# The VectorE operations of a pass over all nodes, cut into pieces of 384 elements a partition

### Which function is being tuned?

```python
h = jnp.maximum(_layernorm(x, axis=-1), 0.0)
x = x + _L0_gnn_ref(h, edge_index, ...)   # segment sum of msg * att, + h @ root_weight + bias
h = jnp.maximum(_layernorm(x, axis=-1), 0.0)
x = x + _L1_gnn_ref(h, edge_index, ...)   # maximum(segment_max(v, col), h)
h = jnp.maximum(_layernorm(x, axis=-1), 0.0)
x = x + _L2_gnn_ref(h, ...)               # relu(h_new): 0 where a node has no edge
h = jnp.maximum(_layernorm(x, axis=-1), 0.0)
x = x + _L3_gnn_ref(h, edge_index, ...)   # GCN convolution, then squared differences over edges
```

### What was edited?

Every two-input operation of `AllNodes` on VectorE that covers 24 nodes a partition (768 elements, or 1536 or 3072 where two or four slots of a node are taken) becomes 2, 4 or 8 instructions of 384 elements. The reductions stay whole. The waits between the steps stay where they were: the last piece of a step signals for all.

```diff
-            s.done(nc.vector.tensor_tensor(S[:, :, :, 0:F], S[:, :, :, 0:F], rep(self.share[:, :, :], F), ALU.mult))
-            s.sync()
-            s.done(nc.vector.tensor_tensor(self.num[:, :, :, :], S[:, :, 0:2, 0:F], S[:, :, 2:4, 0:F], ALU.add))
+            s.done(self.in_parts(8, lambda b: nc.vector.tensor_tensor(
+                S[:, b, :, 0:F], S[:, b, :, 0:F], rep(self.share[:, b, :], F), ALU.mult)))
+            s.sync()
+            s.done(self.in_parts(4, lambda b: nc.vector.tensor_tensor(
+                self.num[:, b, :, :], S[:, b, 0:2, 0:F], S[:, b, 2:4, 0:F], ALU.add)))
...
-            s.done(nc.vector.tensor_tensor(A[:, :, 0:2, 0:F], A[:, :, 0:2, 0:F], A[:, :, 2:4, 0:F], ALU.max))
-            s.sync()
-            s.done(nc.vector.tensor_tensor(acc[0][:, :, :], A[:, :, 0, 0:F], A[:, :, 1, 0:F], ALU.max))
+            s.done(self.in_parts(4, lambda b: nc.vector.tensor_tensor(
+                A[:, b, 0:2, 0:F], A[:, b, 0:2, 0:F], A[:, b, 2:4, 0:F], ALU.max)))
+            s.sync()
+            s.done(self.in_parts(2, lambda b: nc.vector.tensor_tensor(
+                acc[0][:, b, :], A[:, b, 0, 0:F], A[:, b, 1, 0:F], ALU.max)))
...
+    def in_parts(self, n, op):
+
+        for k in range(n):
+            last = op(slice(KB * k // n, KB * (k + 1) // n))
+        return last
```

More of the change, by code:

```diff
@@ L1606, in vector @@
             s.sync()
-            nc.vector.scalar_tensor_tensor(self.diff[:, :, :], X[:, :, :], float(F), rep(self.total[:, :], F),
-                                           ALU.mult, ALU.subtract).then_inc(self.centred, 1)
+            self.in_parts(2, lambda b: nc.vector.scalar_tensor_tensor(
+                self.diff[:, b, :], X[:, b, :], float(F), rep(self.total[:, b], F),
+                ALU.mult, ALU.subtract)).then_inc(self.centred, 1)
             dve.wait_ge(self.fade_ready, c + 1)
@@ L1621, in vector @@
         elif stage == 1:
-            s.done(nc.vector.tensor_tensor(S[:, :, :, 0:F], S[:, :, :, 0:F], rep(self.share[:, :, :], F), ALU.mult))
+            s.done(self.in_parts(8, lambda b: nc.vector.tensor_tensor(
+                S[:, b, :, 0:F], S[:, b, :, 0:F], rep(self.share[:, b, :], F), ALU.mult)))
             s.sync()
-            s.done(nc.vector.tensor_tensor(self.num[:, :, :, :], S[:, :, 0:2, 0:F], S[:, :, 2:4, 0:F], ALU.add))
+            s.done(self.in_parts(4, lambda b: nc.vector.tensor_tensor(
+                self.num[:, b, :, :], S[:, b, 0:2, 0:F], S[:, b, 2:4, 0:F], ALU.add)))
             s.sync()
-            s.done(nc.vector.tensor_tensor(acc[0][:, :, :], self.num[:, :, 0, :], self.num[:, :, 1, :], ALU.add))
-            s.done(nc.vector.tensor_tensor(acc[1][:, :, :], X[:, :, :], along(M.bias0[:, :], KB), ALU.add))
+            s.done(self.in_parts(2, lambda b: nc.vector.tensor_tensor(
+                acc[0][:, b, :], self.num[:, b, 0, :], self.num[:, b, 1, :], ALU.add)))
+            s.done(self.in_parts(2, lambda b: nc.vector.tensor_tensor(
+                acc[1][:, b, :], X[:, b, :], along(M.bias0[:, :], KB // 2), ALU.add)))
             s.sync()
-            nc.vector.tensor_tensor(self.Y_in(), acc[0][:, :, :], acc[1][:, :, :], ALU.add).then_inc(self.xs_used, 1)
+            self.in_parts(2, lambda b: nc.vector.tensor_tensor(
+                self.Y_in()[:, b, :], acc[0][:, b, :], acc[1][:, b, :], ALU.add)).then_inc(self.xs_used, 1)
             dve.wait_ge(self.rooted, 2 * c + 1)
@@ L1640, in vector @@
             s.sync()
-            s.done(nc.vector.tensor_tensor(acc[1][:, :, :], self.Y_in(), acc[0][:, :, :], ALU.add))
+            s.done(self.in_parts(2, lambda b: nc.vector.tensor_tensor(
+                acc[1][:, b, :], self.Y_in()[:, b, :], acc[0][:, b, :], ALU.add)))
             s.sync()
@@ L1644, in vector @@
             s.sync()
-            nc.vector.scalar_tensor_tensor(self.diff[:, :, :], acc[1][:, :, :], float(F), rep(self.total[:, :], F),
-                                           ALU.mult, ALU.subtract).then_inc(self.centred, 1)
+            self.in_parts(2, lambda b: nc.vector.scalar_tensor_tensor(
+                self.diff[:, b, :], acc[1][:, b, :], float(F), rep(self.total[:, b], F),
+                ALU.mult, ALU.subtract)).then_inc(self.centred, 1)
         else:
@@ L1657, in vector @@
             dve.wait_ge(self.h1_ready, c + 1)
-            s.done(nc.vector.tensor_tensor(self.num[:, :, 0, :], self.h[:, :, :], rep(self.rstd[:, :], F), ALU.mult))
+            s.done(self.in_parts(2, lambda b: nc.vector.tensor_tensor(
+                self.num[:, b, 0, :], self.h[:, b, :], rep(self.rstd[:, b], F), ALU.mult)))
             s.sync()
-            s.done(nc.vector.tensor_tensor(self.num[:, :, 1, :], self.num[:, :, 0, :], acc[0][:, :, :], ALU.max))
+            s.done(self.in_parts(2, lambda b: nc.vector.tensor_tensor(
+                self.num[:, b, 1, :], self.num[:, b, 0, :], acc[0][:, b, :], ALU.max)))
             s.sync()
-            s.done(nc.vector.tensor_tensor(acc[0][:, :, :], self.num[:, :, 1, :], acc[1][:, :, :], ALU.add))
+            s.done(self.in_parts(2, lambda b: nc.vector.tensor_tensor(
+                acc[0][:, b, :], self.num[:, b, 1, :], acc[1][:, b, :], ALU.add)))
             s.sync()
@@ L1665, in vector @@
             wait(dve, self.stored, 16 * c)
-            nc.vector.scalar_tensor_tensor(self.Y[:, :, :], R[:, :, 0, 0:F], 0.0, acc[0][:, :, :], ALU.max, ALU.add).then_inc(self.done, 1)
+            self.in_parts(2, lambda b: nc.vector.scalar_tensor_tensor(
+                self.Y[:, b, :], R[:, b, 0, 0:F], 0.0, acc[0][:, b, :], ALU.max, ALU.add)).then_inc(self.done, 1)
             dve.wait_ge(self.done, c + 1)
```

### Where does the old version spend its time?

How to read it: one execution, slowest core, us unless ns; L and a number is a source line. 1 busy time by engine, 2 the same in 40 slices (tenths; PEclk the granted TensorE clock), 3 DMA queues, 4 the chain that set the end, 5 groups by cost and what they waited for, 6 DMA issues and landing times. The chain is left out here.

```text
span 5031.1 us, 31801 instructions
## 1 busy us (share of the span) xinstructions
PE 1897.7 (38%) x6434; PEld 1290.7 (26%) x6434; DVE 3158.5 (63%) x8218; ACT 1211.5 (24%) x2584; POOL 3704.8 (74%) x3172
## 2 busy tenths in 40 slices
PE   1366555661222222226666664333333222222220
PEld 0133322331111111113333332332232122222210
DVE  3477777884555555547666665776775566666665
ACT  0123222331222222212222222222221222222212
POOL 7577777446777777767777776777777788888864
PEclk7677788885555555556666666555555555555555
DMA  7622222223333333323333333455554444444448
GB/s 302 233 78 78 78 81 85 84 62 98 100 99 97 95 98 99 100 62 66 63 64 64 63 64 58 119 131 134 115 117 91 101 114 101 107 110 98 98 89 322
DMA packets 395774, 530.10 MB, mean 105 GB/s; under 512 B 248521, under 2 KB 281210, under 8 KB 380858
## 3 DMA queue, kind: packets, MB, share of 16 engines
q1 hardware_dynamic: 108458, 283.02, 16.3%
q0 software_dynamic: 166208, 97.04, 15.1%
q10 hardware_dynamic: 120912, 148.02, 9.2%
HBM read 337.20 MB, written 190.62 MB: 105 GB/s over the span
## 5 line engine op out<-in xcount | busy, mean ns | idle before, releaser
L1243 POOL DMA_INDIRECT sums<-e_part,sum_at x392 | 675.2, 1722 | 202.4 <-issue 110.4
L1218 PE MATMUL e_psV<-e_V,e_same 128*128 128x33 f32 x1176 | 288.2, 358 | 715.0 <-ACT e_part L1938 454.3
L1218 PEld LDWEIGHTS e_psV<-e_V,e_same 128*128 128x128 f32 x1176 | 262.3, 287 | 776.1 <-issue 750.7
L1243 POOL DMA_INDIRECT square_sums<-e_part,square_at x196 | 384.5, 1962 | 80.7 <-issue 57.3
L1377 PE MATMUL e_psB<-e_WB,e_hT 128*128 128x512 f32 x392 | 325.9, 928 | 303.9 <-DVE e_prod L1441 303.9
L585 PE MATMUL e_psX<-e_WB,e_hT 128*128 128x425 f32 x392 | 250.8, 731 | 257.0 <-DVE e_prod L724 233.8
L498 POOL DMA_INDIRECT softmax<-e_new,softmax_at x196 | 193.5, 987 | 183.0 <-DVE e_new L716 132.0
L286 PE MATMUL e_psT<-ident,e_h 128*128 128x128 f32 x294 | 106.6, 430 | 575.2 <-ACT e_h L1926 208.9
L286 PE MATMUL e_psT<-ident,H 128*128 128x128 f32 x98 | 33.7, 448 | 751.3 <-ACT H L279 751.3
L257 ACT ACTIVATE e_sq<-e_diff 128x256 f32<-128x256 f32 x147 | 61.2, 416 | 925.3 <-DVE e_diff L252 925.3
L888 POOL DMA_INDIRECT maxes<-e_new,max_at x196 | 224.4, 1145 | 75.9 <-issue 60.1
(11 more groups left out here) (306 smaller groups left out, 7267.3 us busy)
## 6 DMA issues: line engine op xcount, KB each, us to landing
H<-softmax ACTq DMA_DIRECT2D x33, 1632.0 KB, 7.3
softmax<-H SPq DMA_DIRECT2D x1, 53312.0 KB, 145.1
e_nA<-maxes ACTq DMA_DIRECT2D x33, 1584.0 KB, 8.0
maxes<-zeros SPq DMA_DIRECT2D x49, 1056.0 KB, 6.1
sums<-zeros SPq DMA_DIRECT2D x49, 528.0 KB, 5.1
e_keys<-keyT_src SPq DMA_DIRECT2D x98, 256.0 KB, 3.7
e_keys<-keyT_dst SPq DMA_DIRECT2D x98, 256.0 KB, 3.3
d_S<-square_sums SPq DMA_DIRECT2D x17, 792.0 KB, 8.4
```

What stands on the lines that cost most here:

```text
L1218: last = nc.tensor.matmul(psV[:, j, :], same[:, j, :], V[:, j, 0:width], start=True, stop=not first)
L1243: nc.gpsimd.indirect_dma_start(out=sums, out_offset=rows_at(at, G * g + j), in_=part[g % 2][:, j, :], in_offset=None, compute_op=ALU.add). ...
```

### How fast was the old version?

| | before |
|---|---|
| median of 3 runs | 5039.71 us (5032.54 to 5040.48) |
| the profiled execution | 5033.25 us, span 5031.1 us |
| VectorE (DVE) busy | 3158.5 us, 63%, 8218 instructions |
| GpSimd (POOL) busy | 3704.8 us, 74%, 3172 instructions |
| TensorE (PE) busy | 1897.7 us, 38% |
| ScalarE (ACT) busy | 1211.5 us, 24% |
| DMA | 530.10 MB, mean 105 GB/s |

### What was predicted before the run?

POOL was taken to pace the square pass and, with waits for landings, the conv pass; savings of 55 and 23 us, 78 us less, gave 4962 us, 8 times in 10 between 4925 and 5010.

### Did it help?

Change in run time: -1.5%.

The kernel with the pieces takes 4964.27 us (median of 4 runs, 4955.04 to 4965.41) against 5040.09 us (4 runs, 5032.54 to 5040.88): ratio 0.9849, 95% interval 0.9832 to 0.9866, so 75.8 us less.

The account below looks back on a forecast made before the run.

Parts of the forecast that it names:

- A POOL issue that begins in a long two-input VectorE operation does its work only when that is over: Last two edge passes: POOL waits out that operation; an add begun inside the 3.35 us node multiply took 3.56 against 1.62.
- POOL gets in at the seam between pieces that are issued without a gap: Last two edge passes: shorter gapless pieces let POOL in between them, leaving waits of 0.2 to 0.3 us where hit.
- one gather that began in a short operation: Conv pass: L1760 began inside L1210 and took only 1.07 us, though successor L1212 had already started when L1210 ended.
- The forecast's way to a slower time: Gapless pieces hold POOL off for the whole, longer run; waits grow a fifth, about 5065 us; slower given 0.06.
- 55 us from the square pass and 23 from the conv pass: Expected savings, 78 us together; nothing else binds the square pass, while landings take back part in the conv pass.
- 130 us of waiting in all: POOL's waits before the change, both passes: adds 74 us (square) and 39 us (conv), plus gathers; about 130 us.
- the 113 that were counted: Add waits in both passes: 0.38 us x 196 = 74 us in square, 0.2 x 196 = 39 us in conv.
- 0.05 to 0.15 us a gather: Last two edge passes: the wait assumed for gathers, some 0.05 to 0.15 us, included in the about 130 us.
- the 0.2 to 0.3 forecast: Last two edge passes: wait in us left where POOL hits a piece of about 0.55 us.
- The 24 extra instructions a chunk cost nothing: VectorE: pieces add 24 instructions, at most 3.6 us a chunk; a third of its time is idle, so nothing counted.

### Why was the prediction right?

The forecast was 4962 us, from 4925 to 5010, and the time is 4964.27 us. The cause of the gain is that GpSimd's indirect transfers, whose issue paces the last two passes over the edges, no longer wait out long VectorE operations with two inputs in SBUF: the waits in the two passes fell from 183.4 to 79.1 us by the timelines, and the time by 75.8 us.

- *A POOL issue that begins in a long two-input VectorE operation does its work only when that is over.* Right. All 28 adds that began in the multiply of 3.35 us ended 1.45 to 1.47 us behind it, and single ones in operations of 1.75 and 0.55 us ended 1.44 and 1.49 us behind those. With only the multiply of 3072 elements cut into 8, the kernel took 4988.9 us against 5030.26; with a reduction of the same 3.35 us in its place, which reads one input, 4993.58 us, and adds that began inside it took their undisturbed 1.57 us. So it is not VectorE being busy. Nor is it the size of what is written: in an operation of 0.69 us that writes 512 elements and has one of its two inputs in PSUM, 57 issues waited at most 0.06 us each, while 26 in one of 0.68 us with the same output and both inputs in SBUF waited 0.34 us on average. It is the second input in SBUF. The Trainium skill, page "SBUF — State Buffer", section "Who interferes with whom", states that a VectorE instruction with two SBUF inputs contends with a GpSimd instruction that reads SBUF, because they share a read interface, and that tensor_reduce never contends on trn2; this trace agrees on both, 2.19 us of mean wait in the multiply and 0.03 us in reductions.
- *POOL gets in at the seam between pieces that are issued without a gap.* Right, and that was the step with the least evidence: one gather that began in a short operation. After the change, an add that began 0.06 us into a piece of 0.55 us waited 0.41 us, though the next piece followed at once; the longest wait in a node operation is 0.42 us. The forecast's way to a slower time (each run of pieces holds POOL off as a whole) would show waits up to the 3.83 us of the multiply's eight pieces; 72 issues that began there waited 0.12 us on average, and 20 of 21 adds that began well inside one of the first seven pieces ended 1.45 to 1.49 us behind that piece.
- *55 us from the square pass and 23 from the conv pass.* Measured 52.0 and 28.1. In the square pass POOL waits for little but itself, and of 54.7 us of busy time saved it gave back 2.8. In the conv pass 48.9 us were saved and 21.0 came back as idle time, about half of it waits for earlier adds to land.
- *130 us of waiting in all.* Too low: 183.4 us, 124.3 of it in adds, near the 113 that were counted, but 59.1 in gathers, where the sum had room for 17. There it was added up wrongly: its own 0.05 to 0.15 us a gather makes 29 to 88 us for the 588 gathers of the two passes, and 0.10 was measured. Of the 130 us, 52 were left for the waits that remain and for what the conv pass gives back; these took 79.1 and 21.0 us (a piece that was hit left 0.16 us on average, less than the 0.2 to 0.3 forecast, but 341 issues hit one, and edge operations kept theirs). So two errors cancelled, and that the forecast came within 2.3 us is luck; that it came within its range is not.
- *The 24 extra instructions a chunk cost nothing.* Right. They added 54.1 us of VectorE time (1.64 us a chunk, where at most 3.6 was estimated: eight pieces of 0.55 us each take 3.83 together). Whole operations with three added reductions a chunk, VectorE at 3203.4 us in place of 3158.5, took 5029.55 us against 5030.26.
- *Which operations carry it.* The forecast did not say. The multiply cut alone brought 41.4 us (95% interval 34.2 to 50.8), all the others without it 38.0 us (29.7 to 46.3). The waits counted in the trace of before had put them at 47 and 29 us, which is at the edge of what these intervals allow. What the traces do show is that such a count cannot be read off operation by operation: when one wait goes, POOL's next issues come earlier and meet the next long operation. With the multiply cut alone, the waits in the addition behind it rose from 5.1 to 27.3 us.

### What carries over to other kernels?

Where GpSimd's indirect transfers set the pace, look in the timeline for transfers whose issue takes longer than its usual length, and for the VectorE operation running when it began; if that is a long one with two inputs in SBUF, cut it into pieces (here 0.55 us each; no other size was run), even if VectorE gets a little busier, as long as VectorE has idle time. Cut all the long ones: a cut in one place moves part of the waits to the next. Nearly the whole gain stays where GpSimd waits for little else, as in the square pass here; elsewhere count off what its transfers' landings will take back.

### What was not expected of the hardware?

- The hold goes one way here. In the two passes of the kernel before, 318 two-input operations of 768 elements began while a POOL issue was running and 45 while none was; both took 0.96 us on average. The issue that was already running wasn't held up either: an add begun at 4410.33 took its 1.62 us though the multiply of 3.35 us began at 4411.01. Only the beginning of an issue meets what VectorE holds. The Trainium skill, page "SBUF — State Buffer", section "SBUF: two separate sides", has whichever of the two starts first keep the shared pair of ports for the whole instruction; where VectorE is first, the rows show that; where GpSimd's issue is first, they do not.
- A long operation costs more than its share. In 32 of the 33 chunks of the kernel before exactly one issue began in the multiply of 3072 elements (2.59 us before its end on average in the first of the two passes, 2.03 in the second). That it is one follows from the hold itself: POOL begins an issue every 2.0 us in the first pass and every 1.7 us in the second (392 in 782.9 us, 588 in 982.2), so nearly every multiply of 3.35 us meets one, which then keeps the next one back. Waiting per us of VectorE time was 0.63 us in the multiply (70.1 us in 33 of 3.35 us), 0.31 in the operations of 1536 (36.3 us in 66 of 1.75 us) and 0.14 in those of 768 (50.2 us in 363 of 0.96 us). Whether the place of the multiply, straight behind a group's edge work, adds to this was not tested.
